# Second token half's attention sums and residual placed ahead of the first half's seats, in a first feed-forward split by token halves

### What does this kernel compute?

```python
x = x + tanh(g_xattn[0]) * wkv(time_decay, time_first, layernorm(x), ctx)            # layer 0
x = x + tanh(g_ffn[0])   * moe0(layernorm(x))       # 8 experts of width 176, top 2, shared one of 352
a = softmax(where(mask, layernorm(x) @ ctx.T / 16, -1e30)) @ ctx                     # layer 1
x = x + tanh(g_xattn[1]) * where(any(mask), a, 0)
x = x + tanh(g_ffn[1])   * (h + moe1(rmsnorm(h)))   # h = layernorm(x); 32 experts of width 128, top 4,
                                                    # 256 seats each, one shared expert
# layers 2 and 3: attention with 32 and 16 heads, dense mixtures of 8 experts
```

### Which lines change?

The work of the first feed-forward is cut in 28 units of one weight tile and one token half. The first six weight tiles run with both halves in turn, as before; then come the first halves of the last eight tiles, and then the second halves of the same eight (the last two tiles first). The split weights of these eight stay in SBUF in buffers that were free. In the second halves gate and up have one PSUM bank each, and routing weights are loaded again by halves. While the second halves run, the first half's residual, norm, attention and second norm are made. Behind the feed-forward the second half's attention and the first half's routing and seats alternate, the second half's sums and residual ahead of the first half's seats; the shared expert's gate and up come between. Seats are numbered by halves, and GpSimd scatters the sixteen of the first half (all four picks) and then those of the second. The key work is spread otherwise: up to two refinements in one step, five of the eight subtractions for layer 3 and the turning of all keys behind the first halves.

```diff
-        KEY_BANKS = (1, 3, 1, 3, 0, 2, 4, 5, 6, 7, 4, 5, 6, 7, 4, 6)
-        KEY_GROUPS = (4, 6, 12, 16)
+        KEY_BANKS = (5, 5, 5, 5, 5, 7, 5, 7, 5, 7, 4, 5, 7, 4, 5, 7)
+        KEYS_TURNED = B
         EARLY = TOP1 - 1
         G = (2, 2, F2 // P, F3 // P)
-        TURNS = [(NT[L] - G[L]) // G[L] for L in range(4)]
+        PAIRS = 6
+        SPLIT_LAST = 2
+        BY_HALF = NT0 - PAIRS
+        SECOND = 2 * PAIRS + BY_HALF
+        UNITS = [(k, h) for k in range(PAIRS) for h in range(2)] + [(k, 0) for k in range(PAIRS, NT0)] + \
+            [(k, 1) for k in list(range(NT0 - SPLIT_LAST, NT0)) + list(range(PAIRS, NT0 - SPLIT_LAST))]
+        STAGE_2 = ((2, 0), (3, 0), (2, 1), (3, 1))
+        A1_BANKS = ((4, 5), (6, 7))
...
+            def routing_rows(k, cols):
+                for lo, hi, row in PIECES[k]:
+                    sp.dma_start(wb[lo:hi, k % 2, cols], routed[0][row, cols].partition_broadcast(hi - lo))\
+                        .then_inc(sem("wb_in", k % 2), 16)
             def loads_0():
 
                 for i in range(NT0):
                     if i >= 2:
                         w_load(a["w0"][i], i % 2, i - 1)
-                        sp.wait_ge(sem("h_full"), 2 * i - 2)
+                        sp.wait_ge(sem("h_full"), 2 * i - 2 if i < PAIRS + 2 else PAIRS + i - 1)
                     if i == SHARED0:
                         routed_out()
-                    for lo, hi, row in PIECES[i]:
-                        sp.dma_start(wb[lo:hi, i % 2, :], routed[0][row].partition_broadcast(hi - lo))\
-                            .then_inc(sem("wb_in", i % 2), 16)
+                    routing_rows(i, slice(0, T if i < PAIRS else HALF))
                     if i == SHARED0:
                         for_later()
+                for u in range(SECOND, 2 * NT0):
+                    sp.wait_ge(sem("h_full"), u - 1)
+                    routing_rows(UNITS[u][0], slice(HALF, T))
 
...
+            for u in range(SECOND - 3):
+                weigh(u)
             pool.wait_ge(sem("late_in"), 16 * 4)
-            inv_sqrt(2, (0,))
-            link(nc.gpsimd.tensor_copy(a1_mask, mask8[:, :, :]))
-            nc.gpsimd.tensor_scalar(a1_neg, a1_mask, -1.0, 1e30, ALU.add, ALU.mult).then_inc(sem("mask"), 1)
-            inv_sqrt(2, (1,))
-            inv_sqrt(3)
+            masks(0)
+            for u in range(SECOND - 3, SECOND + 2):
+                weigh(u)
+            inv_sqrt_2(2, 0)
+            for u in range(SECOND + 2, 2 * NT0):
+                weigh(u)
+            inv_sqrt_2(3, 0)
+            masks(1)
+            inv_sqrt_2(2, 1)
+            inv_sqrt_2(3, 1)
+            pool.wait_ge(sem("seats_zero"), 16 * sum(ZERO_PIECES))
+            pool.wait_ge(sem("seat"), 2)
+            for i in range(TOP1):
+                scatter(i, 0)
             pool.wait_ge(sem("plain_var"), 1)
             nc.gpsimd.tensor_tensor(rstd[:, :], veps[:, :], mhalf[:, :], ALU.pow).then_inc(sem("plain_rstd"), 1)
-            pool.wait_ge(sem("seats_zero"), 16 * sum(ZERO_PIECES))
+            pool.wait_ge(sem("seat"), 4)
             for i in range(TOP1):
-                for t in range(B):
-                    if i == 0 and t % 4 == 0:
-                        pool.wait_ge(sem("seat"), 2 + t // 4)
-                    nc.gpsimd.indirect_dma_start(seats, bass.IndirectOffsetOnAxis(ap=m_to[:, t, i:i + 1], axis=0),
-                                                 x_rows[:, t, :], None, bounds_check=E1 * CAPACITY - 1, oob_is_err=False)\
-                        .then_inc(sem("seated", i), 16)
+                scatter(i, 1)
...
+            def first_half(k, beside):
+                u = PAIRS + k
+                silu(u)
+                if k + 1 < NT0:
+                    gu_hi(k + 1)
+                    down_hi(k + 1)
+                beside(2 * PAIRS - 2 + k - PAIRS)
+                h_hi(u)
...
+            def gate_up(u):
+                k, half = UNITS[u]
+                pe.wait_ge(sem("wgu_lo"), k + 1)
+                if 2 <= u < SECOND:
+                    pe.wait_ge(sem("gated"), u - 1)
+                for n, at_bank, read in ((0, gate_bank(u), "silu_done"), (1, up_bank(u), "gated")):
+                    if u >= SECOND:
+                        pe.wait_ge(sem(read), u)
+                    for c in range(KD):
+                        for i, w in THREE:
+                            last = nc.tensor.matmul(bank(at_bank), split_of(k)[:, w, n * D + c * P:n * D + (c + 1) * P],
+                                                    x16[:, i, c, half * HALF:(half + 1) * HALF],
+                                                    start=(c == 0 and i + w == 0), stop=(c == KD - 1 and w == 1))
...
+                down(0)
+                down(1)
+                for u in range(4, SECOND + 1):
+                    gate_up(u)
+                    down(u - 2)
+                down(SECOND - 1)
+                gate_up(SECOND + 1)
+                for u in range(SECOND + 2, 2 * NT0):
+                    gate_up(u)
+                    if u == SECOND + 4:
+                        a1_scores(0)
+                    if u == SECOND + 6:
+                        a1_values(0)
+                    down(u - 2)
+                    if u == SECOND + 3:
+                        turn_2(2, 0)
+                    if u == SECOND + 5:
+                        a1_turn(0)
+                down(2 * NT0 - 2)
+                down(2 * NT0 - 1)
 
...
-            for n in range(KEY_GROUPS[0]):
+            turn_2(3, 0)
+            turn_keys(0)
+            turn_keys(1)
+            router(1, (0,), A1_BANKS[0][0])
+            turn_2(2, 1)
+            turn_keys(2)
+            a1_scores(1)
+            shared_gate_up(0)
+            a1_turn(1)
+            turn_keys(3)
+            a1_values(1)
+            seat_numbers(0)
+            for n in (4, 5, 6):
                 turn_keys(n)
-            for h in range(2):
-                if h:
-                    for n in range(KEY_GROUPS[0], KEY_GROUPS[1]):
-                        turn_keys(n)
-                    pe.wait_ge(sem("key_ready"), KEY_GROUPS[0])
-                turn(2, halves=(h,))
-                pe.wait_ge(sem("turned"), 2 * KD * 2 + KD * (h + 1))
-                for b in range(4):
-                    t = 4 * h + b
-                    for c in range(KD):
-                        last = nc.tensor.matmul(ps[:, 4 + h, b * S:(b + 1) * S], xT[:, c, t * S:(t + 1) * S],
-                                                ctxT[:, c, t, 1:SEG], start=(c == 0), stop=(c == KD - 1))
-                last.then_inc(sem("a1_mm"), 1)
-            pe.wait_ge(sem("key_ready"), KEY_GROUPS[1])
-            for h in range(2):
-                pe.wait_ge(sem("a1_p"), h + 1)
-                for b in range(4):
-                    last = nc.tensor.transpose(ps[:, 6 + h, b * S:(b + 1) * S], a1_p[:, 4 * h + b, :], ident[:, :])
-                last.then_inc(sem("a1_turn"), 1)
-                pe.wait_ge(sem("a1_pT"), h + 1)
-                for b in range(4 * h, 4 * h + 4):
-                    last = nc.tensor.matmul(ps[:, b // 2, (b % 2) * D:(b % 2 + 1) * D], a1_pT[:, b, :], ctx_sb[:, b, :],
-                                            start=True, stop=True)
-                last.then_inc(sem("a1_pv"), 1)
-            for n in range(KEY_GROUPS[1], KEY_GROUPS[2]):
-                turn_keys(n)
-            turn(3, x_rms)
-            pe.wait_ge(sem("key_ready"), KEY_GROUPS[2])
-            router(1)
+            turn_2(3, 1)
+            turn_keys(7)
+            router(1, (1,), A1_BANKS[1][0])
+            shared_gate_up(1)
+            seat_numbers(1)
             shared()
...
+            K2_SQUARES_AT = {0: (0,), 1: (1,), 2: (2,), 3: (3,)}
+            K2_REFINE_AT = {4: 2, 5: 1}
+            K2_LO_AT = {7: (0,), 8: (1,), 9: (2,), 10: (3,), 11: (4,), 12: (5,), 13: (6,), 14: (7,)}
+            K2_NORMED_AT = {5: (0, 1), 7: (2,), 8: (3,), 9: (4,), 10: (5,), 11: (6,), 12: (7,)}
+            K3_LO_AT = {15: (0,), 16: (1,), 17: (2,)}
...
+            def first_half(k):
+                u = PAIRS + k
+                gated(u)
+                if k + 1 < NT0:
+                    gu_lo(k + 1)
+                    down_lo(k + 1)
+                key_work(2 * PAIRS - 2 + k - PAIRS)
+                h_lo(u)
 
...
+            for u in range(SECOND, 2 * NT0):
+                if u == SECOND + 5:
+                    a1_sums(0)
+                if u == SECOND + 7:
+                    sample(0)
+                gated(u)
+                if u > SECOND:
+                    h_lo(u - 1)
+                if u == SECOND:
+                    link(add_ffn(0)(0))
+                    sample(0)
+                if u == SECOND + 1:
+                    plain_variance(0)
+                if u == SECOND + 2:
+                    normalised_2(2, 0)
+                if u == SECOND + 3:
+                    k3_lo(3)
+                    seat_constants()
+                if u == SECOND + 4:
+                    a1_arg(0)
```

(158 more changed lines are left out.)

599 lines of the change are left out of this document (313 added, 286 removed).

### Where does the old version spend its time?

The page is one execution under the profiler, slowest core; times in us unless marked ns, Lnnn a source line. Parts: engine busy times, 40 slices in busy tenths (PEclk is TensorE's granted clock), DMA queues, the critical chain, the costliest instruction groups (busy, mean ns, idle before and its releaser), DMA issues.

```text
span 1001.0 us, 17168 instructions
## 1 busy us (share of the span) xinstructions
PE 860.3 (86%) x6369; PEld 530.3 (53%) x6369; DVE 678.1 (68%) x1405; ACT 523.3 (52%) x842; POOL 326.5 (33%) x258
## 2 busy tenths in 40 slices
PE   5988999877448778887988999889899899999997
PEld 3434555455326656564544554555455555565654
DVE  7995889779856777274345579667777657744444
ACT  4733355445336887155568743573456785433232
POOL 2631333321773555203035671102354335100000
PEclk9998999979768999897679999999999999999999
DMA  8982433310256876502013453111465445433332
GB/s 275 328 303 74 133 116 111 89 48 1 107 177 212 246 238 187 191 26 64 2 48 111 127 181 93 60 49 33 131 185 160 126 127 161 154 97 101 105 96 89
DMA packets 60207, 129.12 MB, mean 129 GB/s; under 512 B 9283, under 2 KB 25041, under 8 KB 60130
## 3 DMA queue, kind: packets, MB, share of 16 engines
q1 hardware_dynamic: 55522, 119.17, 38.3%
q0 software_dynamic: 4608, 8.94, 2.4%
HBM read 83.95 MB, written 48.27 MB: 132 GB/s over the span
## 4 chain that ended last, share of the span: by engine, by line
PE 48%; DVE 16%; issue 15%; ACT 10%; POOL 5%; DMA 5%; SPq 1%; POOLq 0%; ACTq 0%; DVEq 0%
PE ps L1476 17%; PE ps L1492 8%; DMA arena<-seats 4%; PE ps L1837 2%; PE ps L1563 2%; PE ps L1413 2%; DVE x L2322 2%; PE ps L1823 2%; PE ps L1662 2%; PE ps L1757 1%; POOL seats L745 1%; PE ps L1667 1%; POOL arena L704 1%; ACT arena L1314 1%; DVE stats L2044 1%
## 5 line engine op out<-in xcount | busy, mean ns | idle before, releaser
L1476 PE MATMUL ps<-turned_buf,W 128*128 128x512 f16 x576 | 135.3, 385 | 2.3 <-POOL W L767 1.4
L1476 PE MATMUL ps<-turned_buf,wb 128*128 128x512 f16 x576 | 133.9, 382 | 2.5 <-DVE ctx_sb L2306 2.0
L2306 DVE SCALAR_TENSOR_TENSOR ctx_sb<-ps,ctx_sb 128x512 f32<-128x512 f32 x96 | 66.2, 690 | 100.1 <-PE ps L1476 72.4
L2313 DVE TENSOR_TENSOR ctxT<-ctx_sb,ctxT 128x512 f16<-128x512 f32 x96 | 70.4, 733 | 65.3 <-ACT ctxT L1024 64.8
L764 POOL TENSOR_SCALAR W<-W 128x768 f32<-128x768 f32 x32 | 69.1, 2160 | 130.2 <-ACT wb L1036 68.9
L1024 ACT ACTIVATE ctxT<-ctx_sb 128x512 f16<-128x512 f32 x96 | 60.2, 627 | 93.9 <-DVE ctx_sb L2306 93.8
L1016 ACT ACTIVATE ctx_sb<-ps 128x512 f32<-128x512 f32 x96 | 57.2, 596 | 91.7 <-PE ps L1476 91.5
L1476 PEld LDWEIGHTS ps<-turned_buf,W 128*128 128x128 f16 x576 | 56.1, 100 | 65.1 <-issue 6.9
L1413 PE MATMUL ps<-turned_buf,W 128*128 128x512 f16 x360 | 88.0, 398 | 2.8 <-DVE turned_buf L2279 2.8
L1476 PEld LDWEIGHTS ps<-turned_buf,wb 128*128 128x128 f16 x576 | 55.6, 99 | 63.5 <-DVE ctx_sb L2306 3.5
L752 POOL DMA_INDIRECT slots<-arena x64 | 62.9, 982 | 49.7 <-ACT arena L1087 36.8
(11 more groups left out here) (414 smaller groups left out, 1711.6 us busy)
## 6 DMA issues: line engine op xcount, KB each, us to landing
W<-in_w SPq DMA_DIRECT2D x77, 384.0 KB, 3.6
seats<-k_st SPq DMA_DIRECT2D x8, 1152.0 KB, 10.9
arena<-seats SPq DMA_DIRECT2D x32, 288.0 KB
kept<-W SPq DMA_DIRECT2D x24, 384.0 KB, 4.2
kept<-wb SPq DMA_DIRECT2D x24, 384.0 KB, 4.2
W<-kept SPq DMA_DIRECT2D x24, 384.0 KB, 2.9
wb<-kept SPq DMA_DIRECT2D x24, 384.0 KB
wb<-in_w SPq DMA_DIRECT2D x18, 384.0 KB, 4.4
```

The lines of the kernel that those rows point to most:

```text
L1476: last = nc.tensor.matmul(bank(4 + n), w4[k % 4][:, w, n * D + c * P:n * D + (c + 1) * P], x16[:, i, c, half * HALF:(half + 1) * HALF], st ...
L2306: nc.vector.scalar_tensor_tensor(h_g[:, g % 2, :], bank(5), 1.0 / WSCALE, h_s[:, g % 2, :], ALU.mult, ALU.mult).then_inc(sem("gated"), 1)
L2313: nc.vector.tensor_tensor(h_16[:, g % 2, 1, :], h_g[:, g % 2, :], h_16[:, g % 2, 0, :], ALU.subtract)\
```

### What were the times without the change?

| | before |
|---|---|
| time, median of 3 (lowest to highest) | 1000.72 us (997.31 to 1002.75) |
| profiled execution | 1002.8 us, span 1001.0 us |
| busy: TensorE, VectorE, ScalarE, GpSimd | 860.3, 678.1, 523.3, 326.5 us |
| granted TensorE clock, mean | 0.939 of full speed |
| TensorE busy, 90 to 200 us (first feed-forward) | 102.69 of 110 us |
| TensorE busy, 203 to 279 us (between it and the experts) | 47.79 of 76 us |
| TensorE busy, 279 to 320 us (first experts) | 25.93 of 41 us |

### Faster or slower?

Change in run time: +0.86%.

The changed kernel takes 1008.25 us (median of 6, 1006.95 to 1011.45) against 1001.01 us of the kernel before (median of 6, in the same comparison): ratio 1.0086, 95% interval 1.0060 to 1.0113. The medians lie 7.2 us apart, and the ratio stands for 8.6 us: the changed kernel is slower. Its profiled execution has a span of 1005.4 us.

A forecast was written before the change was run, and what follows sets the result against it. TensorE was taken to bound the first feed-forward, and the chain through VectorE's seats and GpSimd's scatters the stretch behind it. The terms -17 + 6 + 2.5 gave about -8.5 us, so 992 us, between 980 and 1004.

The forecast's parts named there:

- the experts follow the scatters: Behind the feed-forward: earlier seats let scatters and landing end after 80 us instead of 97.5, 17 us won.
- The stalls in the feed-forward: First feed-forward: VectorE, already at 87%, gets doubled refinements and whole-tile weight splits per half tile; 2 to 3 us lost.
- strongest way to the slower side: VectorE paces single-half units and attention, each 4.3 us unit losing 1 to 1.5; about 1007 us; slower overall given 0.13.
- The attention work: First half's attention on TensorE inside the feed-forward: about 6 us added, scores alone 3.78 us at a lowered clock.

### Why was the prediction wrong?

The forecast was 992 us (980 to 1004), by a sum of -17 us from earlier seats, +6 us of attention work in the feed-forward and +2.5 us of stalls there: -8.5 us. Measured were 1008.25 us, 7.2 us more than the kernel before by the medians and 8.6 us by the ratio of 1.0086.

**The main cause.** The changed kernel pays for its new order in the feed-forward and does not collect what it pays for. The feed-forward takes 12.2 us longer (118.0 instead of 105.8 us, from its first down product to VectorE's last subtraction). What this buys is seats whose scatters end 17.1 us sooner after the feed-forward, and of that only 2.8 us reach the fourth expert, which starts 96.4 us after the end of the feed-forward instead of 99.2. So the fourth expert is 12.2 - 2.8 = 9.4 us late. The forecast had +8.5 and -17 for these two: of the 17.9 us between -8.5 and +9.4, 14.2 lie in the scatters' term and 3.7 in the feed-forward. Both halves of this were shown by runs. With each weight split one unit earlier alone, the ratio to the kernel before fell from 1.0086 to 1.0032; with only the first expert done by itself, so that each next expert's rows are turned ahead of the present one's gate and up, it fell to 1.0006; with both edits it was 0.9925.

**The step that failed first: "the experts follow the scatters" (-17 us).** The forecast put the last seats 41 us after the feed-forward (measured 40), the first half's seats at 30 us (29.9) and the scatters' end 17 us sooner (17.1). All three came true (the sum names 6 us of landing and adds 7, and 7.4 us are what the kernel before shows from its last scatter's start). What failed is the step from there to the time: that all of it lay on the path. In the kernel before, the rows of the fourth expert land at 301.3 us and it starts at 302.2, so it looked as if the scatters alone set it. But the first three experts are also written one after the other, at 9.3, 9.4 and 8.5 us in the changed kernel, where none of the second to fourth waits for rows. In the kernel before that was hidden, as eight scatters take about 10.5 us. From its first expert at 272.3 us these three steps give 299.4 us, 2.8 us under the real start; and TensorE's waits for rows in front of the third and fourth expert were only 1.50 and 1.10 us. So by the kernel before alone faster scatters could be reckoned to give about 3 us there, and 2.8 us they gave. The same change of the loop in the kernel before brought nothing (ratio 1.0007), since there TensorE then waits 9.55 and 7.32 us for rows; in the changed kernel it moved the fourth expert from 309.7 to 300.2 us. Even then 12.6 and not 17.1 us reach it, since the first expert still starts 69.4 us after the end of the feed-forward.

**The first expert did not come sooner either.** From the end of the feed-forward to its gate and up it is 69.2 us in both kernels, though half of the attention had left this stretch. VectorE's chain sets it; its two longest waits there (timeline of the changed kernel, the first for the second half's scores on TensorE, the second for ScalarE's rounding behind eight key copies) are:

```profile
227.37 0.69 DVE L2660 SCALAR_TENSOR_TENSOR arena<-ps,arena 128x512 f32<-128x512 f32 x1 [3.41 <-PE ps L1621]
...
259.26 1.29 DVE L2473 TENSOR_TENSOR arena<-arena 128x512 f16<-128x512 f32 x2 [4.23 <-ACT arena L1084]
```

In this stretch its busy time fell by 4.2 us only (61.6 to 57.4), as 4.6 us of steps on the whole-number weights and some subtractions for keys had moved in, and its idle time rose by as much (7.6 to 11.8 us). The forecast knew of the moved key subtractions, but counted them up to the last seats (at 1.33 us each; there they took 0.68 to 0.69) and never the chain behind the seats. With the weight steps back under the feed-forward and the shared expert's rounding ahead of the key copies, the first expert started at 279.7 us instead of 282.5, held by its rows, which landed at 276.7; the ratio was 1.0054, which its interval (1.0027 to 1.0082) does not part from 1.0086.

**The stalls in the feed-forward (+2.5 us) were sized too small.** The first six weight tiles, with both token halves in turn (twelve pair units), take 2.9 us more than the same twelve units before (37.8 instead of 35.0), and the first halves of the last eight tiles behind them (eight single-half units) 10.5 us more (41.8 instead of 31.3). The forecast took units of 4.3 us without a row for them and asked whether VectorE's amount of work fits in. The unit is 3.9 us, and what mattered most was not the amount but the place. In a pair unit the split weights of the next tile are needed two gate and up later; in a single-half unit they are needed in the very next one, and they stand in VectorE's order behind the product of the present one. That makes a loop of gate and up (2.8 us), silu, product and split, 4.77 us in all, and a wait of 3.35 us at its beginning. Splitting one unit earlier took 7.1 us off the single-half units and 6.1 us off the feed-forward. The forecast's strongest way to the slower side named these units and a time of 1007 us, near the measured one, but by another sum: VectorE has too much to do in them and the feed-forward ends over 20 us later. The feed-forward became 12.2 us longer, and most of the units' excess went away with as many splits in another place. For the 3.4 us that stayed, with VectorE busy 32.7 of 34.7 us, the amount of work is not excluded. So that 1007 us came near is luck. The Trainium skill, "PSUM — Partial Sum Buffer", section "Engine vs sequencer instructions", says that the queues of ScalarE and VectorE are strictly first in, first out; the trace agrees, as the split of 0.61 us starts right behind the product at 146.48 us. The 2.9 us of the pair units, where two refinements of the key norms now stand in one step, were not isolated.

**The attention work (+6 us) was sized too large, and something came back beside it.** It is 4.8 us of TensorE, as it ran at the full clock inside the feed-forward (its scores took 1.78 us), where the forecast had taken the scores from 3.78 us at a granted clock of 0.50. Yet the stretch that holds it, the second halves of the last eight tiles, is 1.2 us shorter than the same stretch before (38.3 instead of 39.6). So 6.0 us came back there, a gain that the sum does not have: TensorE's waits of 0.75, 1.12, 0.26 and 3.01 us for VectorE in the kernel before are gone but for 0.34 us, and its matmuls behind the longest ran at a lowered clock. The key subtractions and the steps on the whole-number weights, which VectorE had beside these units, have moved out. With the weight steps put back alone the feed-forward grew by 0.8 us; that the key subtractions made the rest is likely and was not isolated. Together: 2.9 + 10.5 - 1.2 = 12.2 us, where the forecast had 8.5.

### What carries over to other kernels?

When a wait ends last, look for the second limit that lies just beneath it before counting a gain: here, time the stage as if the rows were already there, from the length of its own serial steps, or add up the waits for rows on its way. Here that sum, 1.50 + 1.10 us, lay close to the 2.8 us that faster rows gave. Code that was written in a slow order because its input was slow has to be reordered together with what makes the input fast. When a loop is cut in smaller units, each preparation done "one unit ahead" is now ahead by half the time; check that the chain from a unit's end through the in-order engines to the next unit's start is shorter than the work left to cover it.

### What did the runs show of the hardware?

A wait of 3.35 us on TensorE cost more than itself. The 12 matmuls behind it took 4.08 us where the others take 2.75 (2.6 from start to start), at a mean granted clock of 0.67, so partly at 1.2 and partly at 2.4 GHz (windows view of the changed kernel):

```profile
141.00:145.12 4.12, 4.08 (x14) 1.68 (x15) 3.01 (x4) 0.63 (x1) 1.10 (x1) 0.67 0.55 178
```

In five of the runs of changed orders, a wait of 2.41 or 2.42 us ahead of a down product in the pair units was followed by slower matmuls as well: with the splits one unit earlier the down product took 2.25 us instead of 1.47 and the gate and up behind it 3.69 instead of 2.75, at a granted clock of 0.79 from 119 to 127 us.

VectorE's instructions with two inputs in SBUF stretch when they start while GpSimd multiplies. The changed kernel's timeline, the split of 256 columns alone and, on other buffers, beside GpSimd:

```profile
131.38 0.42 DVE L2486 SCALAR_TENSOR_TENSOR W<-W 128x256 f16<-128x256 f32 x1
...
140.46 1.64 POOL L756 TENSOR_TENSOR arena<-arena,wb 128x512 f32<-128x512 f32 x1 [2.07 <-DVE arena L2453]
...
140.90 1.49 DVE L2486 SCALAR_TENSOR_TENSOR arena<-W,arena 128x256 f16<-128x256 f32 x1
```

0.42 us alone, 1.49 us where it starts 0.44 us after GpSimd's: it ends just after GpSimd does. Tiles of the same names tell the same: an instruction of the key refinement with two inputs of 256 columns took 0.42 us at 135.04 us, with GpSimd idle, and 1.37 us at 137.31, which is 0.56 us after GpSimd's multiplication began. So a unit can have some 1.1 us of VectorE that its work alone does not explain. The key subtractions fit this: in the feed-forward of the kernel before each took 0.68 or 1.76 us, 1.33 us in the mean of five, and those moved behind it in the changed kernel 0.68 to 0.69 us. The Trainium skill, "SBUF — State Buffer", section "Who interferes with whom", says that a VectorE instruction with two SBUF inputs contends with a GpSimd instruction that reads SBUF, and that the port pair they share is an exclusive lock; the trace agrees, as 140.46 + 1.64 + 0.42 is 142.5 and the instruction ends at 142.4 us.
